# Attention's head and the seam between attention and feed-forward in a two-layer kernel

**Profile.** The page is one execution under the profiler, slowest core; times in us unless marked ns, Lnnn a source line. Parts: engine busy times, 40 slices in busy tenths (PEclk is TensorE's granted clock), DMA queues, the critical chain, the costliest instruction groups (busy, mean ns, idle before and its releaser), DMA issues. The chain is left out here.

```text
span 720.4 us, 11482 instructions
## 1 busy us (share of the span) xinstructions
PE 552.0 (77%) x3728; PEld 290.4 (40%) x3728; DVE 522.8 (73%) x1038; ACT 339.7 (47%) x647; POOL 314.9 (44%) x367
## 2 busy tenths in 40 slices
PE   1469998999899895777868778898879796966634
PEld 0223333333333321233435445565556464644423
DVE  3267798888888870376532999999999999998621
ACT  3113787888888883322314225243434443423222
POOL 4555446654653100233122746465646464744110
PEclk9955899999999995699878989999999999999676
DMA  7554585786677415437023481617171716252000
GB/s 228 133 148 117 143 189 145 191 205 165 163 209 172 129 66 153 141 109 202 29 60 56 92 143 15 106 46 118 45 118 46 115 33 99 49 94 55 0 15 15
DMA packets 95705, 78.44 MB, mean 109 GB/s; under 512 B 11264, under 2 KB 89376, under 8 KB 95648
## 3 DMA queue, kind: packets, MB, share of 16 engines
q1 hardware_dynamic: 91168, 71.44, 43.1%
q10 hardware_dynamic: 4480, 6.29, 3.3%
HBM read 31.30 MB, written 29.36 MB: 84 GB/s over the span
## 5 line engine op out<-in xcount | busy, mean ns | idle before, releaser
L271 DVE TENSOR_REDUCE mx<-bank 128x2 f32<-128x512 f32 x256 | 168.1, 685 | 36.2 <-PE bank L153 31.0
L219 ACT ACTIVATE prob<-bank 128x512 f32<-128x512 f32 x256 | 147.1, 603 | 52.2 <-PE bank L160 48.9
L153 PE MATMUL bank<-KS,QS 48*128 48x256 bf16 x512 | 100.3, 291 | 21.9 <-DVE mx L271 10.0
L160 PE MATMUL bank<-QS,KS 50*128 50x256 bf16 x512 | 99.0, 288 | 10.0 <-DMA QS<-mT 9.0
L175 PE MATMUL bank<-prob,VA 128*32 128x256 f32 x1024 | 88.0, 418 | 0.2 <-ACT prob L219 0.2
L826 POOL TENSOR_TENSOR g_xm<-g_z,g_xa 128x256 f32<-128x256 f32 x80 | 53.9, 700 | 67.2 <-DVE g_z L1189 67.2
L1200 DVE TENSOR_TENSOR_SCAN g_S<-bank,g_a 128x256 f32<-128x256 f32 x128 | 77.5, 665 | 4.0 <-POOL g_a L842 4.0
L842 POOL TENSOR_TENSOR g_a<-g_vbc,g_k 128x1016 f32<-128x1016 f32 x32 | 75.9, 2373 | 0.0
L153 PEld LDWEIGHTS bank<-KS,QS 48*128 48x128 bf16 x512 | 29.9, 96 | 102.1 <-DVE mx L271 67.9
L314 POOL TENSOR_TENSOR parts<-rest,zero 128x512 bf16<-128x512 f32 x16 | 16.6, 1040 | 100.5 <-DVE rest L289 100.5
L1203 DVE TENSOR_TENSOR g_S<-g_S,g_r 128x1024 f32<-128x1024 f32 x32 | 59.7, 1866 | 1.1
(11 more groups left out here) (144 smaller groups left out, 1063.5 us busy)
## 6 DMA issues: line engine op xcount, KB each, us to landing
g_vbc<-g_v SPq DMA_DIRECT2D x128, 128.0 KB, 3.9
raw_scratch<-raw SPq DMA_DIRECT2D x16, 512.0 KB, 3.4
stack_scratch<-parts SPq DMA_DIRECT2D x32, 192.0 KB, 2.6
QS<-stack_scratch SPq DMA_DIRECT2D x32, 192.0 KB, 3.5
KS<-stack_scratch SPq DMA_DIRECT2D x32, 192.0 KB, 4.4
xin<-in_x_ctx ACTq DMA_DIRECT2D x16, 256.0 KB, 3.1
stack_scratch<-parts SPq DMA_DIRECT2D x32, 128.0 KB, 2.7
q_scratch<-qkvT SPq DMA_DIRECT2D x16, 128.0 KB, 3.4
```

The costliest lines, as they stand in the source:

```text
L153: m = nc.tensor.matmul(SM[s % 2][:, a * T:(a + 1) * T], QS[b.slot][rows, 2 * tp + a, qb * 128:(qb + 1) * 128], KS[b.slot][rows, 2 * tp + a ...
L160: m = nc.tensor.matmul(SC[u % 2][:, a * T:(a + 1) * T], KS[cur.slot][rows, 2 * tp + a, kb * 128:(kb + 1) * 128], QS[cur.slot][rows, 2 * tp ...
L219: nc.scalar.activation(prob[u % NPROB][:, :, :].rearrange("p a t -> p (a t)"), SC[u % 2][:, :], ACT.Exp, scale=1.0 / math.sqrt(D0)).then_i ...
L271: nc.vector.tensor_reduce(mx[:, qb, NTILE * hh + 2 * tp:NTILE * hh + 2 * tp + 2], SM[hh][:, :].rearrange("p (a t) -> p a t", a=2), AX_X, A ...
```

**Starting point.**

| what | us |
|---|---|
| median of 3 runs | 723.33 |
| lowest, highest | 720.97, 724.29 |
| the profiled execution, and its span | 722.22, 720.4 |
| first maximum taken (L271) | at 33.26 |
| exponents (L219), first and last start | 63.8, 293.2 |
| last maxima split (L298) | at 262.91 |
| den store issued, then the transfers QS<-mT of the last batch | 269.69, 271.08 |
| copy of the last context (L226) | at 294.97 |
| 90 to 108: matmuls started, granted clock | 183, 1.00 |
| 252 to 288: granted clock | 0.78 |
| 108 to 144: VectorE busy, TensorE busy | 31.51, 31.88 of 36 |

**Computes.**

```python
q = layer_norm(transpose(x + pos_enc), ln_q_g, ln_q_b)
kv = layer_norm(transpose(ctx_2048 + pos_enc), ln_kv_g, ln_kv_b)
Q, K, V = split(q @ Wq), split(kv @ Wk), split(kv @ Wv)
attn = einsum('bhqd,bhkd->bhqk', Q, K) / sqrt(DH)
ctx = einsum('bhqk,bhkd->bhqd', softmax(attn, axis=-1), V)
r = ctx @ Wo + q
h = layer_norm(r, ffn_ln_g, ffn_ln_b)
out = gelu(h @ W1 + b1) @ W2 + b2 + r
...
# second layer: _L1_xattn_ref(out, ctx_2048, ...), a recurrence with its own projections and norms
```

**Modification.** In the head, x of the first batch is the first transfer of ScalarE's queue, and each later one is issued a turn earlier; the position table has a semaphore of its own; GpSimd takes the first three batches' deviations ahead of the parts, and VectorE norms these batches; half of the memsets move behind the first norm; ident_b is cast on ScalarE.

At attention's end, the denominators are handled in three parts (batches 0 to 7, 8 to 11, 12 to 15) in place of two (0 to 11, 12 to 15). Part 0 is read back in turn 11 and its reciprocals are stored in turn 12, part 1 in turns 14 and 16, behind the transfers QS<-mT of the turn. den holds rows of 256 in place of 512. The loads of pairs 0 and 1 stand in turn 15, those of pairs 2 and 3 in turns 16 and 17. TensorE's projections and transposes of pairs 0 and 1, and ScalarE's first f_h, stand between the units of turns 16 and 17 (guests). The third part is inverted after pair 3's first steps. The loops of the feed-forward part are unrolled, and its banks in PSUM are others.

```diff
...
+FILL = 3
...
-        return {"x": turn(3), "a": turn(2), "l": turn(1), "b": turn(0), "h": turn(-1), "t": turn(-2)}
+        return {"v": v, "y": turn(4), "x": turn(3), "a": turn(2), "l": turn(1), "b": turn(0), "h": turn(-1), "t": turn(-2)}
...
-    def tensor(pe):
+    def tensor(pe, guests):
...
+                if (p["v"], s) in guests:
+                    guests[p["v"], s]()
...
+                    if h.n == 0:
+                        pe.wait_ge(env["ident_cast"], 1)
...
+    def scalar(act, guests):
+        def load_x(x):
+
+            need(act, pos_added, x.n - 1)
+            act.dma_start(xin[x.slot][:, :, :, :], W["x_ctx"][bass.ds(x.n, 1), :, :, :, :].rearrange("o t w b c -> (o t) w b c")).then_inc(x_in[x.slot], 16)
...
-            if p["x"]:
-                x = p["x"]
-                need(act, pos_added, x.n - 1)
-                act.dma_start(xin[x.slot][:, :, :, :], W["x_ctx"][bass.ds(x.n, 1), :, :, :, :].rearrange("o t w b c -> (o t) w b c")).then_inc(x_in[x.slot], 16)
+            if p["y"]:
+                load_x(p["y"])
...
-                    if isinstance(a.n, int) and a.n == 0:
-                        act.wait_ge(consts_in, NCONST)
...
+        load_x(Turn(0))
         act.wait_ge(env["const_set"], 3)
         for k in range(SLOTS):
             nc.scalar.activation(VA[k][:, :, :, :].rearrange("p k h d -> p (k h d)"), zero[:, 0, 0:1].broadcast_to((128, NQB * H0 * 32)),
                                  ACT.Copy).then_inc(va_zero, 1)
+        act.wait_ge(consts_in, NCONST)
+        nc.scalar.activation(ident_b[:, :], ident[:, :], ACT.Copy).then_inc(env["ident_cast"], 1)
         iterations(act, run)

...
+                if s == 11 and x and x.n < FILL:
+                    dve.wait_ge(rstd_ready, x.n + 1)
+                    need(dve, channels_ready, x.n)
+                    for j in range(4):
+                        last = nc.vector.tensor_scalar(xn[:, j, :], xpe[x.slot][:, j, :], mv[:, j, 0:1], rstd[:, j:j + 1], ALU.subtract, ALU.mult)
+                    last.then_inc(normed, 1)
+                    if x.n == 0:
+                        clear_rest(dve)
...
+        def deviation(x):
+
+            pool.wait_ge(aggr_done, x.n + 1)
+            need(pool, normed, x.n)
+            nc.gpsimd.tensor_tensor(rstd[:, :], mv[:, :, 1], epst[:, 0:4], ALU.add).then_inc(var_done, 1)
+            pool.wait_ge(var_done, x.n + 1)
+            nc.gpsimd.tensor_tensor(rstd[:, :], rstd[:, :], half[:, 0:4], ALU.pow).then_inc(rstd_ready, 1)
...
-                    pool.wait_ge(consts_in, NCONST)
+                    pool.wait_ge(pos_in, 16)
...
+            if x and x.n < FILL:
+                deviation(x)
             if a:
                 pool.wait_ge(rest_done, a.n + 1)
                 part = parts[a.slot]
                 nc.gpsimd.tensor_tensor(part[:, :, 1, :], rest[:, :, :], zero[:, :, :].broadcast_to((128, 2, T)), ALU.add).then_inc(part2_done, 1)
                 pool.wait_ge(part2_done, a.n + 1)
                 nc.gpsimd.tensor_tensor(part[:, :, 2, :], rest[:, :, :], part[:, :, 1, :], ALU.subtract).then_inc(part3_done, 1)
-            if x:
-                pool.wait_ge(aggr_done, x.n + 1)
-                nc.gpsimd.tensor_tensor(rstd[:, :], mv[:, :, 1], epst[:, 0:4], ALU.add).then_inc(var_done, 1)
-                pool.wait_ge(var_done, x.n + 1)
-                nc.gpsimd.tensor_tensor(rstd[:, :], rstd[:, :], half[:, 0:4], ALU.pow).then_inc(rstd_ready, 1)
+            if x and x.n >= FILL:
+                deviation(x)
...
-        sp.dma_start(pe_tab[:, :, :], W["pos"]).then_inc(consts_in, 16)
+        sp.dma_start(pe_tab[:, :, :], W["pos"]).then_inc(pos_in, 16)
+        sp.dma_start(ident[:, :], W["ident"]).then_inc(consts_in, 16)
...
+            if p["v"] in guests:
+                guests[p["v"]]()
...
-        for k in range(SLOTS):
+        for k in range(SLOTS // 2):
+            nc.vector.memset(KS[k][:, :, :].rearrange("p t q -> p (t q)").bitcast(F32), BF16_ONES).then_inc(stack_set, 1)
+
+    def clear_rest(dve):
+
+        for k in range(SLOTS // 2, SLOTS):
             nc.vector.memset(KS[k][:, :, :].rearrange("p t q -> p (t q)").bitcast(F32), BF16_ONES).then_inc(stack_set, 1)
         for k in range(SLOTS):
...
-DEN_CHUNKS = ((0, 12), (12, 16))
+DEN_CHUNKS = ((0, 8), (8, 12), (12, 16))
+NDEN = len(DEN_CHUNKS)
+EARLY = 2
...
-    Y, T1, T2, FF, O = pb[0], (pb[1], pb[6]), pb[2], pb[3:5], pb[5]
+    ge = [sb(f"f_ge{s}", [128, F0, FP * T], F32) for s in range(2)]
+    o = [sb(f"f_o{s}", [128, FP, T], F32) for s in range(2)]
+    Y, T1, T2, FF, O = pb[0], pb[1], pb[6], (pb[7], pb[2]), pb[3]
...
-        for v in (0, 1):
-            run(*plan(0, v, True))
+        for v in range(NPAIR + 2):
+            run(*plan(v))
             for step in then.get(v, ()):
                 step()
-        with engine.Fori(1, NPAIR // 2 - 1) as it:
-            for c in (0, 1):
-                run(*plan(it, c, False))
-        for v in range(NPAIR - 2, NPAIR + 2):
-            run(*plan(0, v, True))
-            for step in then.get(v, ()):
-                step()

     def load_denominators(sp, k):

         b0, b1 = DEN_CHUNKS[k]
         n = 4 * (b1 - b0)
-        for g2 in range(2):
-            src = scr["raw"][b0:b1].rearrange("b (j r) g q -> (b j) r g q", j=4)[:, D0, 2 * g2:2 * g2 + 2, :]
-            sp.dma_start(den[k][n * g2:n * g2 + n, :].rearrange("p (g q) -> p g q", g=2), src).then_inc(den_in, 16)
+        src = scr["raw"][b0:b1].rearrange("b (j r) g q -> (b j) r g q", j=4)[:, D0, :, :]
+        for g in range(4):
+            sp.dma_start(den[k][n * g:n * g + n, :], src[:, g, :]).then_inc(den_in, 16)
...
     def store_reciprocals(sp, k):

+        sp.wait_ge(den_done, k + 1)
         b0, b1 = DEN_CHUNKS[k]
         n = 4 * (b1 - b0)
-        sp.wait_ge(den_done, k + 1)
-        view = scr["rden"][b0:b1].rearrange("b j d (h g) q -> h (b j) d (g q)", h=2)
-        for g2 in range(2):
-            sp.dma_start(view[g2], den[k][n * g2:n * g2 + n, :].unsqueeze(1).broadcast_to((n, D0, 512))).then_inc(den_out, 16)
-
-    def load(sp, a):
-
+        view = scr["rden"][b0:b1].rearrange("b j d g q -> (b j) d g q")
+        for g in range(4):
+            sp.dma_start(view[:, :, g, :], den[k][n * g:n * g + n, :].unsqueeze(1).broadcast_to((n, D0, T))).then_inc(den_out, 16)
+
...
+        sp.wait_ge(den_out, (chunk_of(n) + 1) * DEN)
...
-        load_denominators(sp, 1)
-        with sp.Fori(1, NPAIR // 2 - 1) as it:
-            for c in (0, 1):
-                load(sp, Pair(it, c))
-        store_reciprocals(sp, 1)
-        sp.wait_ge(den_out, 64)
-        for c in (NPAIR - 2, NPAIR - 1):
-            load(sp, Pair(0, c))
+        load_denominators(sp, NDEN - 1)
+        load(sp, 4)
+        load(sp, 5)
+        store_reciprocals(sp, NDEN - 1)
+        for n in range(6, NPAIR):
+            load(sp, n)
...
-            if nxt:
+            if nxt and nxt.n >= EARLY + 2:
...
-        context(Pair(0, 0))
+            if nxt and EARLY <= nxt.n < EARLY + 2:
+                context(nxt)
+        for n in range(EARLY):
+            context(Pair(0, n))
...
+            if a and a.n >= EARLY:
+                projected(a.n)
+            if b and b.n >= EARLY - 1:
+                channels(b.n)
+            if a and a.n >= EARLY:
+                tokens(a.n)
...
+        def opening():
+            pe.wait_ge(env["weights_in"], env["nweights"])
+            projected(0)
+        guests = {(NB, 3): opening, (NB, 6): lambda: tokens(0), (NB, 9): lambda: projected(1),
+                  (NB, 15): lambda: channels(0), (NB + 1, 1): lambda: tokens(1)}
+        return guests, lambda then: iterations(pe, run, then)
...
+        def opening():
+            act.wait_ge(env["weights_in"], env["nweights"])
+            features(0)
+        return {(NB + 1, 1): opening}, lambda then: iterations(act, run, then)
...
-        n = 8 * (DEN_CHUNKS[k][1] - DEN_CHUNKS[k][0])
-        dve.wait_ge(den_in, 32 * k + 32)
+        dve.wait_ge(den_in, DEN * k + DEN)
+        n = 16 * (DEN_CHUNKS[k][1] - DEN_CHUNKS[k][0])
         nc.vector.reciprocal(den[k][0:n, :], den[k][0:n, :]).then_inc(den_done, 1)
...
-        iterations(dve, run, {1: [lambda: invert(dve, 1)], **then})
+        iterations(dve, run, {3: [lambda: invert(dve, NDEN - 1)], **then})
...
-            def denominators():
-                phases[0]["stored"](sp, DEN_CHUNKS[0][1])
-                phases[1]["early_denominators"](sp)
-            phases[0]["sync"](sp, {NB - 1: denominators, NB: lambda: phases[1]["early_pairs"](sp)})
+            ffn = phases[1]
+
+            def denominators(k):
+                phases[0]["stored"](sp, DEN_CHUNKS[k][1])
+                ffn["load_denominators"](sp, k)
+
+            def opening_pairs():
+                ffn["load"](sp, 0)
+                ffn["load"](sp, 1)
+
+            def reciprocals_and_pair():
+                ffn["store_reciprocals"](sp, 1)
+                ffn["load"](sp, 2)
+
```

(92 more changed lines are left out.)

41 lines of the change are left out of this document (17 added, 24 removed).

**Forecast.** The prediction took head waits, the scores' wait for the maxima and feed-forward stalls as bounds where the change acts; 8 - 3 + 9 + 7.5 + 6 = 27.5 us off gave 696 us, range 687 to 707.

**After the run.** Faster: a run takes 3.2% less time than it did.

The kernel after takes 700.4 us (median of 4 runs, 693.29 to 707.68) against 722.15 us for the kernel before on the same chip (4 runs, 716.22 to 724.29): ratio 0.968 (95% interval 0.962 to 0.974), which is about 23 us of 722. Predicted were 696 us, with a range of 687 to 707. The profiled execution took 700.24 us; its span is 697.3 us, 23.1 us shorter than before.

A forecast was written before the change was run, and what follows sets the result against it.

The forecast's parts named there:

- Two pairs in attention's last turns: Attention's end: pairs 0 and 1 between exponents save two steps of 5.8 us, less some 4 us of matmuls; 7.5 net.
- The row of maxima no longer behind the reciprocals: Attention's last two turns: the scores' 9.0 us wait for maxima issued behind the first reciprocals goes; 9 us off.
- Fewer stalls of the later pairs: Feed-forward part, pair 0 to pair 7: of 12.5 us of stalls 6 us go; the last reciprocals still hold pair 6.
- The head: Kernel's start: x and positions start at once, VectorE norms three batches, the third batch's wait mostly ends; about 8 us off.
- What the denominators cost inside attention: Attention: splitting the reciprocals and putting two where VectorE is nearly full gives an estimated 3 us back.
- The sum: Head to last pair: 8 - 3 + 9 + 7.5 + 6 = 27.5 us won, all on the path.
- The way to a slower end: Attention: guests and waits hold the clock low 60 us more, 30 us lost, time 730 us; chance of slower 0.03.

**Why the time came out near the prediction, and which steps of it missed.**

The main cause of the measured 23 us lies at the end of attention and the start of the feed-forward part. Two effects of like size make it: two pairs of the feed-forward part run inside attention's last turns (11.6 us), and the row of maxima no longer waits in the queue behind the reciprocals (12.5 us).

- **Two pairs in attention's last turns.** With the matmuls of pairs 0 and 1 put back behind the last exponents, and the loads in an order that blocks nothing, the kernel took 0.984 (0.980 to 0.988) of the time before; with them between the exponents, 0.968 (0.962 to 0.974). The difference is 11.6 us (6 to 17 by the intervals), two pairs at the steady 5.8 us. In the profiles it is 10.6 us behind attention's last context, and 4.3 us in the last two turns, which ran at a clock of 0.50 without the pairs' steps (26.5 us) and at 1.00 with them (22.2 us). The prediction had 11.6 us less 4 us for the exponents' stream. That price was set too high: at a clock of 1.00 the last two turns took 22.2 us with the pairs' steps in them and 19.6 us without (in the kernel before with the row of maxima issued first), so 2.6 us, from one profile each.
- **The row of maxima no longer behind the reciprocals.** The prediction took 9 us off for the scores' wait. The wait of 9.0 us fell to nothing, as predicted. It had cost 12.5 us, since TensorE came out of it at the lower clock: with this one transfer moved ahead of the reciprocals' store in the kernel before, the last two turns fell from 32.1 to 19.6 us. The prediction priced the wait and not what it does to the clock. That move alone did not shorten the kernel measurably (1.000, 0.992 to 1.009): pair 0 then waited 5.7 us for its reciprocals, and its profile lost 4.8 us in the unchanged part behind. That it pays together with reciprocals stored turns earlier is argued from that wait, not tested.
- **Fewer stalls of the later pairs.** Of 12.5 us of stalls between pair 0 and pair 7 the prediction expected 6 us to go. With the pairs' steps put back behind attention and the rest of the change kept, the stretch from the last context to the last pair was 48.2 us against 54.6 before, so 6.4 us. What the prediction said would still hold pair 6, the last reciprocals, does: its sum comes 9.0 us behind pair 5's, against the steady 5.8.
- **The head.** Predicted 8 us. The trace of the kernel after is 8.0 us ahead in turn 10; with the new head alone the lead was 10.6 us there and still 9.4 us in turn 15. So the claim that it lies on the path held. The size is less sure than the equal numbers look: at the end of turn 0 the lead is 5.9 us in the kernel after and 7.9 with the head alone, and a kernel with the old head drifted 3.1 us ahead by turn 10. The head is worth about 6 to 8 us, and the rest of the lead is scatter.
- **What the denominators cost inside attention.** This is the step that failed. The prediction called VectorE nearly full and estimated 3 us for putting two reciprocals there. The lead fell by 7.3 us, from 8.0 us in turn 10 to 0.7 in turn 15. The reciprocals, 1.7 us each, can be 3.4 us of it; as a sum that is no more than the scatter of these turns, but turn 15 alone took 12.9 us with its reciprocal and 11.5 with it cut to one column. The other part, 3.9 us, comes from the denominators' transfers, which the prediction left out although it had just named this very mechanism for the end: their loads and their eightfold store stand in the SP queue ahead of the next stacks and of the row of maxima. In turn 12 that row was issued 7.3 us behind its split in place of 5.2, behind the loads; TensorE stood still for 2.2 us, and then ran at a granted clock near 0.50 for some 7 us. In turn 13, behind the store, it was issued 8.6 us behind its split in place of 5.0; there the slowed TensorE did not have to wait. With the reciprocals cut to one column and the transfers kept, turns 10 to 15 took 73.6 us against 72.9, with a wait of 3.9 us in turn 13; with the transfers left out and the reciprocals kept, 69.0 us with the clock at 1.00 in turns 12 and 13; before the change 65.6 us. The Trainium skill, "DMA: Bandwidth & Descriptors", section on queues, rings and completion order, says that SP owns one row of rings and that each DMA engine consumes descriptors in ring order; by that rule what is issued last starts behind what stands ahead of it. The trace agrees in the kernel before, where the row of maxima was issued 1.4 us behind the start of the reciprocals' store and TensorE got it 8.4 us later. In turns 12 and 13 of the kernel after, the delay that the trace shows lies ahead of the issue, in the time that SP needs for the transfers before it: four stores of reciprocals took it 3.6 us.
- **The sum.** Up to the last pair the change won 27.5 us, just the sum predicted. That is luck, as two errors cancel: the prediction had 4 us too little loss inside attention (3 us against 7.3), and 4 us too little gain at its end (22.5 us against 26.9). The measured total is some 5 us smaller, mostly since the recurrent part behind it, whose work is unchanged, took 375.3 us in the profile and not 370.8. From the last pair's sum to the end the profiles took from 364.6 to 375.6 us, in no order that follows the edits, so these 4.4 us lie within the scatter.
- **The way to a slower end**, a clock held low for 60 us of attention, did not come: from 54 to 72 us the granted clock was 1.00 where the kernel before had 0.50. That is no merit of the change, as the kernel before with only the row of maxima moved also had 1.00 there. It did 107 matmuls in this stretch, against 92 at 0.50, so the prediction's price was read wrongly: the 183 matmuls that it set against the 92 come from a later stretch, where the pipeline is full, and most of the difference is not the clock's.

What stays open: why the last two turns ran at 1.00 in the kernel after (22.2 us) and at 0.50 with the same head and denominators and fewer matmuls in them (26.2 us). TensorE waited 0.4 us at most in either. Both kernels without the pairs' steps there had the low clock, so it may come with their absence, but the kernel before with the row of maxima moved had no such steps and ran at 1.00. And 27.5 us is one profile's figure; by the times alone the gain is 18 to 27 us.

**What to carry to other kernels.**

When a transfer is moved to an earlier place, read what stands behind it in the same queue there. A small transfer that the next stage needs (here 8 KB each) is best issued ahead of bulk that can wait, and the bulk early enough that its own reader finds it done; the order alone was worth nothing measurable here. A wait of TensorE can cost more than its own length, by the time at the lower clock behind it: here 9.0 us of wait were 12.5 us of time.

The lead over the old kernel, taken at marks that both traces have, shows at once which part of a change wins and which loses, where the total hides a loss of 7 us inside a gain of 27.

**What the runs showed of the hardware that was not expected.**

The recurrent part does the same in every kernel here, and its length still moved by some 11 us. The windows of this part, up to the end, of the kernel before, of the kernel after, and of the kernel with the pairs' steps behind attention:

```profile
355.40:720.40 365.00, 274.90 (x1328) 181.91 (x1328) 278.73 (x468) 130.88 (x253) 169.42 (x192) 0.90 0.36 66
```

```profile
327.80:697.30 369.50, 280.44 (x1328) 185.59 (x1328) 278.58 (x468) 130.99 (x253) 169.19 (x192) 0.87 0.36 65
```

```profile
344.90:703.70 358.80, 272.38 (x1328) 180.91 (x1328) 272.53 (x468) 131.04 (x253) 169.97 (x192) 0.89 0.37 67
```

The counts are the same to the instruction, and 369.5 and 358.8 us lie 3% of that part apart. The granted clock (0.90, 0.87, 0.89) goes with it in part only: the highest clock has not the shortest time. In the shortest one VectorE was busy for 272.5 us in place of 278.6, with the same 468 instructions; why is open. For a kernel of this kind a change under 1% can't be read from three or four times; the marks within the traces can still place it.
